# Graph layer on one core: node rows laid 49 per partition, table made in SBUF, three groups gathered from x, table fetches from the seventh group

**Profile.** How to read it: one execution, slowest core, us unless ns; L and a number is a source line. 1 busy time by engine, 2 the same in 40 slices (tenths; PEclk the granted TensorE clock), 3 DMA queues, 4 the chain that set the end, 5 groups by cost and what they waited for, 6 DMA issues and landing times.

```text
span 973.4 us, 19604 instructions
## 1 busy us (share of the span) xinstructions
PE 797.2 (82%) x6525; PEld 637.7 (66%) x6525; DVE 596.7 (61%) x893; ACT 415.4 (43%) x1106; POOL 719.4 (74%) x746
## 2 busy tenths in 40 slices
PE   0053398999899898998999989899899899898984
PEld 0043377877677777777777767777677777776773
DVE  0956468666666666656656666666665665666651
ACT  3356643344433444344433444344433444344432
POOL 5747878777777777777777777777777777777773
PEclk9985589999999999999999999999999999999996
DMA  4643433443334433434334433433333333443321
GB/s 125 176 129 80 134 81 89 96 99 99 81 97 101 99 86 93 101 95 101 86 92 101 101 89 89 99 99 97 83 97 97 100 89 89 100 101 97 84 72 33
DMA packets 94415, 93.93 MB, mean 96 GB/s; under 512 B 47462, under 2 KB 69095, under 8 KB 94142
## 3 DMA queue, kind: packets, MB, share of 16 engines
q1 hardware_dynamic: 70430, 57.12, 21.7%
q0 software_dynamic: 23552, 36.18, 16.8%
q10 hardware_dynamic: 416, 0.43, 0.1%
HBM read 88.84 MB, written 4.81 MB: 96 GB/s over the span
## 4 chain that ended last, share of the span: by engine, by line
POOL 67%; issue 24%; PE 1%; ACT 1%; DVE 1%; POOLq 1%; DMA 0%; SPq 0%; DVEq 0%
POOL hsrc L410 67%; PE tr_ps L980 0%; ACT pick L502 0%; POOLq L433 0%; DMA hsrc<-h_rows,idx 0%; ACT sums L541 0%; DMA idx<-src 0%; PE tr_ps L1016 0%; POOLq L93 0%; ACT pick L506 0%; DVE e_stats L712 0%; POOLq L436 0%; DVE msg L755 0%; DVE hsrc L650 0%; DVE hsrc L648 0%
## 5 line engine op out<-in xcount | busy, mean ns | idle before, releaser
L410 POOL DMA_INDIRECT hsrc<-h_rows,idx x703 | 682.5, 971 | 225.2 <-issue 213.7
L997 PE MATMUL row_ps<-table,choose 128*128 128x288 bf16 x4655 | 592.6, 288 | 33.1 <-DVE choose L736 32.8
L997 PEld LDWEIGHTS row_ps<-table,choose 128*128 128x128 bf16 x4655 | 451.1, 98 | 158.1 <-DVE choose L736 30.5
L736 DVE TENSOR_TENSOR choose<-col_ids,const_ps 128x3200 bf16<-128x3200 bf16 (+1 forms) x190 | 331.8, 1784 | 18.4 <-PE row_ps L997 13.4
L511 ACT ACTIVATE msg<-msg 128x768 f32<-128x768 f32 x103 | 86.8, 843 | 501.8 <-DVE msg L770 494.0
L770 DVE TENSOR_TENSOR msg<-msg,hsrc 128x768 f32<-128x768 f32 x99 | 95.3, 962 | 269.2 <-DMA hsrc<-h_rows,idx 268.8
L968 PE MATMUL win_ps<-pick,msg 128*96 128x80 f32 x1660 | 170.3, 258 | 73.0 <-ACT msg L511 70.1
L968 PEld LDWEIGHTS win_ps<-pick,msg 128*96 128x96 f32 x1660 | 158.2, 172 | 96.8 <-issue 92.7
L502 ACT ACTIVATE pick<-node_id,less_rel 128x80 f32<-128x80 f32 x830 | 219.0, 346 | 0.0
L506 ACT ACTIVATE pick<-pick 128x640 f32<-128x640 f32 x104 | 76.5, 736 | 3.3
L420 POOL DMA_INDIRECT hsrc<-x,idx x32 | 34.6, 1080 | 15.3 <-issue 9.4
(11 more groups left out here) (107 smaller groups left out, 150.7 us busy)
## 6 DMA issues: line engine op xcount, KB each, us to landing
msg<-edge_attr SPq DMA_DIRECT2D x103, 336.0 KB
hsrc<-h_rows,idx POOLq DMA_INDIRECT x703, 2.5
src_all<-src SPq DMA_DIRECT2D x95, 64.0 KB, 3.0
msg<-edge_attr SPq DMA_DIRECT2D x103, 48.0 KB
xm<-x SPq DMA_DIRECT2D x2, 1152.0 KB, 23.1
h_rows<-hm SPq DMA_DIRECT2D x2, 1152.0 KB, 4.8
out<-hm SPq DMA_DIRECT2D x24, 96.0 KB
idx<-src SPq DMA_DIRECT2D x103, 3.5 KB
```

The source lines that it names most:

```text
L410: nc.gpsimd.indirect_dma_start(out=hsrc_s[:, j * D:(j + 1) * D], out_offset=None, in_=h_rows, in_offset=bass.IndirectOffsetOnAxis(ap=idx_s ...
L736: nc.vector.tensor_tensor(choose[:, k0:k1, :], col_ids[:, k0:k1, :], src_ps.unsqueeze(1).broadcast_to([P, k1 - k0, P]), ALU.is_equal).then ...
L997: last = nc.tensor.matmul(row_ps[s % 2][:, 0:PARTS * D], choose[:, k, :], table[:, k, :, :].rearrange("p c d -> p (c d)"), start=(k == 0), ...
```

**Timings so far.**

| | before |
|---|---|
| median of 3 runs | 977.71 us (977.02 to 979.22) |
| profiled execution | 975.29 us |
| span of its profile | 973.4 us |
| mean granted TensorE clock | 0.955 |
| busy: PE, DVE, ACT, POOL | 797.2, 596.7, 415.4, 719.4 us |
| chain that ended last | POOL 67%, issue 24%, PE 1%, ACT 1%, DVE 1% |

**Reference program.**

```python
h = jnp.maximum(_layernorm(x, axis=-1), 0.0)        # x: 6250 x 96
msg = jax.nn.relu(h[src] + edge_attr)               # 106250 edges, sorted by dst
aggr = jax.ops.segment_sum(msg, dst, num_segments=6250)
y = jax.nn.relu((h + aggr) @ W1 + b1) @ W2 + b2
out = x + (h + jax.nn.relu(y))
```

**Change tried.** Node rows are laid so that partition p holds the 49 rows 49p to 49p+48, both for x (`xk`) and h (`hk`). x is loaded in two column halves, each as 112, 15 and 1 partitions, one half on the SyncE queue and one on ScalarE's. The destination lists are processed by VectorE ahead of x. The table is made from h in SBUF and no longer read back from DRAM. Three groups (NX) are gathered from x in place of four, and table fetches start with the seventh group (FG = 6) in place of the ninth. x + h is formed after the eighth group and goes through DRAM to come back in the layout of the output blocks; the SyncE queue waits for that between the loads of the 12th and the 13th group.

```diff
-    FG = FR * NS
+    FG = 6
+    NX = 3
+    late = [-(-(FG - s) // NS) for s in range(NS)]
+    assert NS < FG <= FR * NS
...
-    AJ = 3
+    AJ = 8
...
+    KL = N - (P - 1) * TK
+    assert TA < KL <= TK
+    WHOLE = P - 16
+    NW = NF - NF % 16
...
-    x_main = x[0:NM, :].rearrange("(j p t) d -> p j (t d)", p=P, t=BC)
+    x_rows = x[0:(P - 1) * TK, :].rearrange("(p k) d -> p (k d)", k=TK)
+    x_end = x[(P - 1) * TK:N, :].rearrange("(o k) d -> o (k d)", o=1)
...
-        h_rows_main = h_rows[0:NM, :].rearrange("(j p t) d -> p j (t d)", p=P, t=BC)
-
-
-        xm = sb("xm", [P, NJ, BC * D])
+        xh_rows = nc.dram_tensor("xh_rows", (P * TK, D), F32, kind="Internal").ap()
+        xh_table = xh_rows.rearrange("(p k) d -> p (k d)", k=TK)
+        xh_main = xh_rows[0:NM, :].rearrange("(j p t) d -> p j (t d)", p=P, t=BC)
+
+
+        xk = sb("xk", [P, TK * D])
+        hk = sb("hk", [P, TK * D])
+
+        xm = xk[:, 0:NC * D].rearrange("p (j c) -> p j c", j=NJ)
+        hm = hk[:, 0:NC * D].rearrange("p (j c) -> p j c", j=NJ)
...
+        h_rest = choose[:, :, :].rearrange("p k e -> p (k e)")[:, 0:TA * D * 2].bitcast(F32)
...
-        HB = 2
-        NH = NJ // HB
-        hcopy_steps = NH + 1
+        HB = 4
+        hsteps = [(k, min(k + HB, TK)) for k in range(0, TK, HB)]
+        NH = len(hsteps)
+
+        def landed(s, rnd):
+
+            if isinstance(rnd, int) and rnd < late[s]:
+                return 16 * EG * (rnd + 1)
+            return 16 * late[s] + 16 * PG * (rnd + 1)
...
-            for s in range(NS):
+            for s in range(2):
                 load_idx(s, s, FIRST)
-            for k in range(2):
-                half = slice(k * NJ // 2, (k + 1) * NJ // 2)
-                sp.dma_start(xm[:, half, :], x_main[:, half, :]).then_inc(half_in[k], 16)
-            sp.wait_ge(xt_zeroed, 1)
-            sp.dma_start(xt[0:NT, :], x[NM:N, :]).then_inc(tail_in, 16)
+            sp.dma_start(xk[0:WHOLE, 0:TA * D], x_rows[0:WHOLE, 0:TA * D]).then_inc(half_in[0], 16)
+            sp.dma_start(xk[WHOLE:P - 1, 0:TA * D], x_rows[WHOLE:P - 1, 0:TA * D]).then_inc(half_in[0], 16)
+            sp.dma_start(xk[P - 1:P, 0:TA * D], x_end[:, 0:TA * D]).then_inc(half_in[0], 16)
+            for s in range(2, NS):
+                load_idx(s, s, FIRST)
             for s in range(NS):
                 load_attr(s, s, FIRST)
             sp.dma_start(t_msg[:, :], edge_attr[E1:E, :]).then_inc(t_attr_in, 16)
@@ -332,20 +352,19 @@
             sp.dma_start(w2b[D:D + 1, :], b2.rearrange("(o d) -> o d", o=1)).then_inc(weights_in, 16)
             sp.dma_start(b1c[:, :], b1.rearrange("(d o) -> d o", o=1)).then_inc(weights_in, 16)
 
-            for k in range(2):
-                half = slice(k * NJ // 2, (k + 1) * NJ // 2)
-                sp.wait_ge(h_done, k + 1)
-                sp.dma_start(h_rows_main[:, half, :], hm[:, half, :]).then_inc(h_stored, 16)
-            sp.dma_start(h_rows[NM:NM + P, :], ht[:, :]).then_inc(h_stored, 16)
-            sp.wait_ge(h_stored, 48)
-            sp.dma_start(h_wave[:, 0:TA * D], h_table[:, 0:TA * D]).then_inc(wave_in, 16)
-
-            for s in range(NS):
-                load_group(NS + s, s, 1)
-                if s == NS - 1:
-                    sp.wait_ge(wave_lo, 1)
-                    sp.dma_start(h_wave[:, 0:(TK - TA) * D], h_table[:, TA * D:TK * D]).then_inc(wave_in, 16)
-            with sp.Fori(2, LAG + 1) as i:
+            for b, (k0, k1) in enumerate(batches):
+                sp.wait_ge(h_done, b + 1)
+                sp.dma_start(h_table[:, k0 * D:k1 * D], hk[:, k0 * D:k1 * D]).then_inc(h_stored, 16)
+
+            for g in range(NS, (FR + 1) * NS):
+                load_group(g, g % NS, g // NS)
+
+            sp.wait_ge(xh_done, 1)
+            sp.dma_start(xh_table, xk[:, :]).then_inc(xh_stored, 16)
+            sp.wait_ge(xh_stored, 16)
+            sp.dma_start(xm, xh_main).then_inc(xh_in, 16)
+            sp.dma_start(xt[0:NT, :], xh_rows[NM:N, :]).then_inc(xh_in, 16)
+            with sp.Fori(FR + 1, LAG + 1) as i:
...
-            for s in range(NS):
-                pool.wait_ge(idx_in[s], 2 * 16)
+            for s in range(NX):
+                pool.wait_ge(idx_in[s], 16)
+                pool.wait_ge(idx_last[s], 16)
                 for j in range(EG):
                     nc.gpsimd.indirect_dma_start(
                         out=hsrc[s][:, j * D:(j + 1) * D], out_offset=None, in_=x,
                         in_offset=bass.IndirectOffsetOnAxis(ap=idx[s][:, j:j + 1], axis=0),
                     ).then_inc(gathered[s], 16)
-            pool.wait_ge(h_stored, 48)
-            pool.wait_ge(edges_in, 6 * 16)
-            nc.gpsimd.indirect_dma_start(
-                out=t_hsrc[:, :], out_offset=None, in_=h_rows,
-                in_offset=bass.IndirectOffsetOnAxis(ap=tail_src[:, 0:1], axis=0),
-            ).then_inc(t_gathered, 16)
-            for s in range(NS):
-                pool.wait_ge(idx_in[s], 4 * 16)
-                gather(idx[s], hsrc[s], gathered[s], range(EG))
-            with pool.Fori((2 * FR + 1) * 16, (ROUNDS + FR + 1) * 16, 16) as arrived:
+            pool.wait_ge(h_stored, 32)
+            pool.wait_ge(tail_in, 32)
+            for g in range(NX, FR * NS):
+                s, rnd = g % NS, g // NS
+                pool.wait_ge(idx_in[s], 16 * (rnd + 1))
+                if g < FG:
+                    pool.wait_ge(idx_last[s], 16 * (rnd + 1))
+                gather(idx[s], hsrc[s], gathered[s], range(EG if g < FG else PG))
+                if g == NX:
+                    nc.gpsimd.indirect_dma_start(
+                        out=t_hsrc[:, :], out_offset=None, in_=h_rows,
+                        in_offset=bass.IndirectOffsetOnAxis(ap=tail_src[:, 0:1], axis=0),
+                    ).then_inc(t_gathered, 16)
+            with pool.Fori(16 * (FR + 1), 16 * (ROUNDS + 1), 16) as arrived:
...
-            act.dma_start(dst_row[0:NF, :], dst_main).then_inc(edges_in, 16)
-            act.dma_start(tail_src[:, :], src[E1:E].rearrange("(e o) -> e o", o=1)).then_inc(edges_in, 16)
-            act.dma_start(tail_dst[:, :], dst[E1:E].rearrange("(o e) -> o e", o=1)).then_inc(edges_in, 16)
-
+            act.dma_start(dst_row[0:NW, :], dst_main[0:NW, :]).then_inc(edges_in, 16)
+            act.dma_start(dst_row[NW:NF, :], dst_main[NW:NF, :]).then_inc(edges_in, 16)
             part_row = dst_row[NF:NG, 0:GPE].rearrange("g (p j) -> g p j", j=PG)
             act.dma_start(part_row[:, :, 0:RT], dst_part).then_inc(edges_in, 16)
             act.dma_start(part_row[:, :, RT:PG], dst_part[:, :, 0:PG - RT],
                           allow_slow_non_contiguous=True).then_inc(edges_in, 16)
             act.dma_start(dst_row[NF:NG, GPE:GE], dst[E1 - P:E1].rearrange("(o e) -> o e", o=1)).then_inc(edges_in, 16)
+            act.wait_ge(x_padded, 1)
+            act.dma_start(xk[0:WHOLE, TA * D:TK * D], x_rows[0:WHOLE, TA * D:TK * D]).then_inc(half_in[1], 16)
+            act.dma_start(xk[WHOLE:P - 1, TA * D:TK * D], x_rows[WHOLE:P - 1, TA * D:TK * D]).then_inc(half_in[1], 16)
+            act.dma_start(xk[P - 1:P, TA * D:KL * D], x_end[:, TA * D:KL * D]).then_inc(half_in[1], 16)
+            act.dma_start(tail_src[:, :], src[E1:E].rearrange("(e o) -> e o", o=1)).then_inc(tail_in, 16)
+            act.dma_start(tail_dst[:, :], dst[E1:E].rearrange("(o e) -> o e", o=1)).then_inc(tail_in, 16)
...
+            for b, (k0, k1) in enumerate(batches):
+                act.wait_ge(var_done, b + 1)
+                nc.scalar.activation(rstd[:, k0:k1], var[:, k0:k1], ACT.Sqrt, bias=eps[:, 0:1]).then_inc(std_done, 1)
+            for b, (k0, k1) in enumerate(batches):
+
+                act.wait_ge(scale_ready, b + 1)
+                for k in range(k1 - AJ, k1):
+                    nc.scalar.activation(hk[:, k * D:(k + 1) * D], xk[:, k * D:(k + 1) * D], ACT.Relu,
+                                         bias=shift[:, k:k + 1], scale=rstd[:, k:k + 1])
+                act.wait_ge(scaled, b + 1)
+                rest = slice(k0 * D, (k1 - AJ) * D)
+                nc.scalar.activation(hk[:, rest], hk[:, rest], ACT.Relu).then_inc(h_done, 1)
...
+            def high_part(b):
+                act.wait_ge(h_done, b + 1)
+                nc.scalar.copy(table[:, k0:k1, 0, :], hk[:, k0 * D:k1 * D].rearrange("p (k d) -> p k d", d=D)
+                               ).then_inc(wave_hi, 1)
...
+                nc.scalar.copy(table[:, k0:k1, 1, :], h_rest[:, 0:(k1 - k0) * D].rearrange("p (k d) -> p k d", d=D)
+                               ).then_inc(wave_mid, 1)
+
+            def copy_h(j):
+                k0, k1 = hsteps[j]
+                act.wait_ge(h_tr, j + 1)
+                nc.scalar.copy(
+                    sums[:, 0:P * TK].rearrange("f (p k) -> f k p", k=TK)[:, k0:k1, :],
+                    tr_ps[j % 2][0:D, 0:(k1 - k0) * P].rearrange("f (k p) -> f k p", p=P)).then_inc(h_copied, 1)
+
+            high_part(0)
             std_of_rows(0)
```

(187 more changed lines are left out.)

6 lines of the change are left out of this document (1 added, 5 removed).

**After the run.** New time over old: 0.9869, so faster.

| | before | after |
|---|---|---|
| median on the same chips | 978.47 us (4 runs) | 965.43 us (964.31 to 968.12, 4 runs) |
| profiled execution | 975.29 us | 965.0 us |
| span of its profile | 973.4 us | 963.0 us |

The ratio of the times is 0.9869, with a 95% interval from 0.9854 to 0.9884: 1.3% faster. The forecast was 969.5 us, from 962 to 981.

The account below looks back on a forecast made before the run. GpSimd's indirect gathers and its waits for index lists were taken to set the end. Gains of 5.5 + 2.9 + 2.5 = 10.9 us, less 3 us charged for the x + h round trip, gave net 8 us: 969.5 us, range 962 to 981.

Parts of the forecast that it names:

- Step 1: GpSimd around the fifth group: with x and h earlier, the 8.6 us wait before it and 2.9 us behind it go.
- Step 2: Load of x: long contiguous rows need far fewer descriptors than the load that took 15.06 us to issue.
- Step 3: Kernel start: x at 19 us, h at 40, stored at 45; new 5.5 us wait before the fourth group.
- Step 4: GpSimd's indirect gathers, 736 before: issuing two fewer gives 2.5 us.
- Step 5: x + h through DRAM before the 13th group: 3 us GpSimd wait charged; at worst a 20 us stall, 987 us.
- The sum: GpSimd up to the 13th group: 5.5 + 2.9 + 2.5 = 10.9 us gained, 3 us charged, net 8 us.

**Why the prediction was right, and where its reasons were wrong.**

**The main cause** is one line of the change that neither the prediction nor the description of the change mentions: the destination list, 103 rows in one transfer, is loaded as 96 and 7 rows. That line alone, put into the kernel before, took it from 978.79 to 962.22 us (ratio 0.9834, 0.9809 to 0.986). The whole change has 0.9869 (0.9854 to 0.9884). So everything else in it brings nothing beyond that line; it rather costs 2 to 3 us, with intervals that overlap at their ends (the profiled spans fell by 12.7 us with the line alone and by 10.4 with the whole change). The changed kernel with that line alone undone took 985.78 us, 0.8% more than the kernel before (ratio 1.0078, 1.0052 to 1.0104). So the forecast of a faster kernel came true through a line that it did not price; the change without it was slower.

**How the line acts.** In the kernel before, the destination transfer used 6.3% of the DMA engines' time from 10 to 20 us, the time of one engine of 16, while SyncE's queue, which loads x, moved 0.02 MB in these 10 us. It moved 1.22 MB from 20 to 27 us, when the list was nearly through, and x landed at 26.07 us. With the list as 96 and 7 rows 3.33 MB moved from 10 to 20 us (2.88 of them on SyncE's queue, x and the edge attributes behind it), and the unchanged load of x landed at 11.42. That the shares of x on the one busy engine stood behind the list is inferred from these figures; no view names the engines. From x the delay runs down the chain to GpSimd, whose gathers set the end: in the changed kernel with x held back by 18.4 us the span grew by 18.1 us. The run with the line undone lost its time in another way: the changed kernel works on the list before x, and the list came only at 33.49 us.

**Step 1, right: x and h earlier remove GpSimd's waits.** The prediction said that the wait of 8.6 us before the fifth group's gathers and that of 2.9 us behind it go. Waits for index lists of the gathers from h fell from 11.5 to 0.3 us. It took these for all waits for index lists; a third one of 5.8 us, before the very first gather, fell to 4.2.

**Step 2, wrong: why x is earlier.** The prediction put it down to long contiguous pieces, because the two loads of x took 15.06 us to issue. Issue was a symptom: with the destination list split, the same two loads were issued in 1.28 us. In the changed kernel, x in pieces of 768 bytes was worked on at 19.53 in place of 14.91 us, and the time was 967.12 us. Long pieces were worth 2 to 3 us there, which the intervals (ratios 0.9904 and 0.9869) do not quite separate from nothing.

**Step 3, mis-sized: how early.** It put x at 19 us and a new wait of 5.5 us for h before the fourth group. VectorE began on x at 14.91, and there was no such wait. The fifth group started at 52.40, not at 56.3.

**Step 4, mis-sized: two gathers fewer give 2.5 us.** Busy time of GpSimd rose by 2.8 us instead. With fetches from the table again from the ninth group, and so two gathers more, the ratio was 0.9866 against 0.9869. What the two gathers save goes into gathers that are stretched beside VectorE's additions: time above 0.944 us per gather sums up to 24.1 us before and to 28.9 after, of which 2.2 and 7.7 lie behind 200 us. There, a gather that starts 0.04 to 0.12 us after an addition of messages and rows (0.96 us) takes 1.7 us; this comes nine times after and once before. What decides how often a run meets it no run here shows.

**Step 5, a real risk that cost nothing here: the round trip of x + h.** It was charged with 3 us of waiting. SyncE's queue was taken for 14.5 us (112.16 to 126.67), and the 13th group's gathers began at 139.44 without a wait. With x held back and four groups gathered from x, the same group waited 6.64 us.

**The sum.** By place on GpSimd: up to the fifth group 5.5 us were forecast and 9.45 gained (61.85 to 52.40). From there to the 13th group 5.4 less the 3 charged were forecast and 1.98 gained (the start moved from 150.87 to 139.44, 11.43 us in all). One reason for so little is that the gather that the addition of x and h stretches (5.98 us) now lies in this stretch; before, it lay behind the 13th group's start (4.72 us, at 157.88). Behind the 13th group nothing was forecast and 1.03 us lost. That makes 7.9 us forecast and 10.4 measured between the spans (13.0 between the medians). That the number came so near is in part luck: errors of both signs offset, and the early x had another cause than the one forecast. Gathering three groups from x in place of four was worth nothing that these runs show: with four the kernel took 963.95 us.

**What to carry to other kernels.**

Before a large relayout, look at the first microseconds of the trace by DMA queue. A queue that stays at one sixteenth of the engines' time (6.3% here) may be a transfer that runs on one engine, and other transfers may be late with it. Loading 96 rows, a multiple of 16, and the other 7 in a transfer of its own is a two-line change that here was worth all of the rewrite. A long time to issue a transfer may say that another transfer holds it up, not that its pieces are small: 15.06 us here became 1.28 with the pieces as they were.

**What was not expected of the hardware.**

A gather by GpSimd that starts while VectorE adds two tensors in SBUF, or 0.05 us before, ended here 0.8 to 0.9 us after that addition. In the kernel after, the addition of x and h ends at 105.81 + 5.05 = 110.86 us. The gather that began 0.05 us before it ends at 111.74, and the next starts 6.28 us behind the start of this one, where 1.25 is usual. With the addition cut to 96 elements the gather took 0.94 us and the span fell from 963.0 to 957.4 us (ratio 0.9808, 0.9784 to 0.9831, against 0.9869). Before the change it was the same (4.72 us beside an addition of 4.96), so this is no part of the gain. VectorE being busy is not enough: beside the comparison that builds `choose`, of which one input lies in SBUF and one in PSUM, a gather of the kernel after keeps its 0.94 us, and none of the 276 that started beside these comparisons took over 0.96:

```profile
102.63 1.75 DVE L750 TENSOR_TENSOR choose<-col_ids,const_ps 128x3072 bf16<-128x3072 bf16 x1 [1.05 <-PE row_ps L1014]
...
103.27 0.94 POOL L429 DMA_INDIRECT hsrc<-h_rows,idx  x1 [0.30 <-issue]
```

The Trainium skill ("SBUF — State Buffer", section "Who interferes with whom") says that an addition of two SBUF tensors holds up GpSimd's reads, and infers that it spares the writing of descriptors. A gather with an index list in SBUF is held up here, by 5.0 us; which of its accesses is blocked no run shows.
